# Routing links over four steps in place of two, and GpSimd's row norms behind the split of the maxima

### What does this kernel compute?

```python
x = x + attn(layernorm(x), wq, wk, wv, wo, bo)      # softmax(q k^T / sqrt(8)) v, 16 heads
flat = layernorm(x).reshape(T, D)                   # T = 8192, D = 128
probs = softmax(flat @ router_w.T)
topk_p, topk_i = top_k(probs, 2)
topk_w = topk_p / max(topk_p.sum(-1), 1e-9)
combine = zeros((T, E)).at[rows, topk_i].add(topk_w)
for e in range(E):                                  # E = 8
    out += square(relu(flat @ w_fc[e].T)) @ w_proj[e].T * combine[:, e]
out += square(relu(flat @ shared_fc.T)) @ shared_proj.T
x = x + out
```

### What was edited?

For the first five of the eight groups the 30 links stand over four steps instead of two and a bit: links 2 to 29 come behind the row maxima of heads 12 to 15 of the group's first step and heads 0 to 3 and 12 to 15 of the three steps that follow. The count on TensorE with its copy comes one step later for these groups, and the scatters of their batches two steps later. The last three groups keep their places. In each step GpSimd now begins with the outgoing norm, after a wait for the last part of the split maxima (batch t - 1), and the incoming norm follows it.

```diff
--- before.py
+++ after.py
@@ -366,14 +366,32 @@
         def flat(a):
             return a.rearrange("p b q d -> p (b q d)")
 
-        LINK_SLOT = {0: 0, 1: 1, 25: 28, 26: 29, 27: 30, 28: 31, 29: 32}
-        LINK_SLOT.update({n: n + 4 for n in range(2, 25)})
+
+        FREE = [step * H + h for step in range(U) for h in (0, 1, 2, 3, 12, 13, 14, 15) if step * H + h >= 6]
+        EVEN_SLOT = {0: 0, 1: 2}
+        EVEN_SLOT.update({n: FREE[n - 2] for n in range(2, LINKS)})
+        LATE_SLOT = {0: 0, 1: 1, 25: 28, 26: 29, 27: 30, 28: 31, 29: 32}
+        LATE_SLOT.update({n: n + 4 for n in range(2, 25)})
+        EVEN = GROUPS - 3
+
+        def link_slots(g):
+            return EVEN_SLOT if g < EVEN else LATE_SLOT
+
+        def count_at(t):
+            for g in range(GROUPS):
+                if t == U * g + 2 * U + (2 if g < EVEN else 1):
+                    return g
+            return None
+
+        def scatters_at(t):
+            return [b for b in range(B) if t == b + 2 * U + (4 if b // U < EVEN else 2)]
 
         def links_at(t, h):
             found = []
             for g in range(GROUPS - 1):
                 s = (t - (U * g + 2 * U)) * H + h
-                found += [(g, n) for n in sorted(LINK_SLOT) if LINK_SLOT[n] == s]
+                slots = link_slots(g)
+                found += [(g, n) for n in sorted(slots) if slots[n] == s]
             return found
 
         def batch_scattered(eng, b):
@@ -605,14 +623,17 @@
                 pool.tensor_tensor(rows[:, b % RR, :, 0:D], centred2[:, :, :],
                                    rstd2[:, :].unsqueeze(2).broadcast_to([P, QB, D]), ALU.mult).then_inc(xn2_ready, 1)
 
+
             for t in range(FIRST, DRAIN):
+                wait(pool, m_lo_ready, min(t, B))
+                normalise_out(t - 4)
                 for n in range(len(X_GROUPS)):
                     if X_GROUPS[n][1] == t + 3:
                         rstd_in(n)
                 normalise_in(t + 3)
-                normalise_out(t - 4)
                 qk_lo(t + 2)
-                scatter(t - 10)
+                for b in scatters_at(t):
+                    scatter(b)
             normalise_out(B - 2)
             scatter(DRAIN - 10)
             normalise_out(B - 1)
@@ -813,8 +834,8 @@
                         concT_use(t)
                     if h == AT["route"] and on(t - 4):
                         route(t)
-                    if h == AT["count"] and t % U == 1 and 0 <= (t - 9) // U < GROUPS:
-                        count((t - 9) // U)
+                    if h == AT["count"] and count_at(t) is not None:
+                        count(count_at(t))
                     if h == AT["wo"] and on(t - 3):
                         project_o(t)
                     if h == AT["q"] and on(t + 2):
@@ -1013,8 +1034,8 @@
                         xn2T_copy(t)
                     if h == AT["concT"] and on(t - 3):
                         concT_copy(t)
-                    if h == AT["count"] and t % U == 1 and 0 <= (t - 9) // U < GROUPS:
-                        counts_copy((t - 9) // U)
+                    if h == AT["count"] and count_at(t) is not None:
+                        counts_copy(count_at(t))
                     if h == AT["route"] and on(t - 4):
                         logits_copy(t)
                     if h == ACT_AT["o"] and on(t - 2):
```

### What did one profiled run look like?

One profiled execution on the slowest core, in us unless ns is written; L12 is line 12 of the kernel. 1 busy time (PEld: TensorE's weight loads), 2 busy tenths in 40 slices (PEclk: granted clock), 3 DMA queues, 4 the chain that ended last, 5 costly groups with the idle time before them and its releaser, 6 DMA issues.

```text
span 907.5 us, 22242 instructions
## 1 busy us (share of the span) xinstructions
PE 843.2 (93%) x7696; PEld 573.4 (63%) x7696; DVE 732.7 (81%) x1786; ACT 575.4 (63%) x1164; POOL 502.8 (55%) x615
## 2 busy tenths in 40 slices
PE   2779999999999999999999788999999999999995
PEld 1324454444444454444444577999999999999985
DVE  6769999999999999998996567677777777777672
ACT  2148888888888888878888533545545545545441
POOL 6222344375666767676555566055555555555497
PEclk9999999999999999999999998999999999999998
DMA  6666454566555555555530014345545555553387
GB/s 185 131 134 154 119 121 109 117 164 141 132 132 125 132 121 140 121 139 131 140 98 29 26 59 160 98 144 160 167 147 163 165 148 165 161 151 118 99 264 224
DMA packets 108357, 123.28 MB, mean 136 GB/s; under 512 B 13463, under 2 KB 81175, under 8 KB 108247
## 3 DMA queue, kind: packets, MB, share of 16 engines
q1 hardware_dynamic: 99158, 102.70, 43.4%
q0 software_dynamic: 9088, 19.15, 6.2%
HBM read 69.91 MB, written 51.00 MB: 133 GB/s over the span
## 4 chain that ended last, share of the span: by engine, by line
PE 50%; DVE 21%; POOL 13%; issue 10%; DMA 2%; SPq 1%; ACT 1%; POOLq 0%; DVEq 0%; ACTq 0%
PE ps_s L847 11%; DVE neg_max L1112 11%; PE ps_o L721 6%; PE ps_st L863 6%; PE ps_o L863 6%; PE ps_turn L863 5%; PE ps_s L687 5%; PE ps_st L847 3%; POOL slot_rows L557 3%; POOL row_place L635 2%; PE ps_shared L829 2%; PE ps_st L710 2%; POOL x_all L640 1%; POOL qk_place L590 1%; DMA place<-mT 1%
## 5 line engine op out<-in xcount | busy, mean ns | idle before, releaser
L1112 DVE TENSOR_REDUCE neg_max<-ps_s 128x2 f32<-128x512 f32 x512 | 335.7, 675 | 27.6 <-PE ps_s L687 25.3
L923 ACT ACTIVATE prob_place<-ps_st 128x512 f32<-128x512 f32 x512 | 292.9, 601 | 56.9 <-PE ps_st L710 51.0
L626 POOL DMA_INDIRECT pair_rows<-y,mark_row x156 | 149.8, 960 | 141.2 <-DVE mark_row L1299 77.1
L687 PE MATMUL ps_s<-k_place,place 48*128 48x256 bf16 x1024 | 184.3, 283 | 30.4 <-DVE neg_max L1112 13.5
L710 PE MATMUL ps_st<-place,k_place 51*128 51x256 bf16 x1024 | 180.1, 276 | 1.9 <-ACT prob_place L923 1.4
L991 ACT ACTIVATE k_place<-prob_place 128x512 f32<-128x512 f32 x148 | 93.3, 631 | 125.1 <-DVE prob_place L1282 116.4
L687 PEld LDWEIGHTS ps_s<-k_place,place 48*128 48x128 bf16 x1024 | 65.9, 95 | 136.9 <-issue 60.3
L557 POOL DMA_INDIRECT slot_rows<-row_place,choice_row x128 | 126.4, 988 | 39.8 <-issue 35.2
L721 PE MATMUL ps_o<-prob_place,v_aug 128*32 128x256 f32 x2048 | 145.9, 392 | 0.0
L1282 DVE TENSOR_SCALAR prob_place<-ps_s 128x512 f32<-128x512 f32 x165 | 113.8, 691 | 11.6 <-PE ps_s L847 7.1
L590 POOL TENSOR_TENSOR qk_place<-qk_place 128x512 bf16<-128x512 f32 x32 | 37.0, 1157 | 154.2 <-ACT qk_place L962 114.5
(11 more groups left out here) (166 smaller groups left out, 1404.0 us busy)
## 6 DMA issues: line engine op xcount, KB each, us to landing
k_parts<-qk_place SPq DMA_DIRECT2D x96, 128.0 KB
place<-q_parts SPq DMA_DIRECT2D x64, 192.0 KB, 4.0
k_place<-k_parts SPq DMA_DIRECT2D x64, 192.0 KB, 4.6
place<-slot_rows SPq DMA_DIRECT2D x39, 272.0 KB, 3.2
place<-in_w_fc SPq DMA_DIRECT2D x39, 256.0 KB, 3.2
place<-in_w_proj SPq DMA_DIRECT2D x39, 256.0 KB, 2.7
row_place<-pair_rows SPq DMA_DIRECT2D x32, 256.0 KB, 3.2
q_parts<-qk_place SPq DMA_DIRECT2D x32, 192.0 KB
```

The lines of the kernel that those rows point to most:

```text
L626: pool.indirect_dma_start(out=pair_rows, out_offset=bass.IndirectOffsetOnAxis(mark_row[:, j % V, q:q + 1], 0), in_=y[:, j % V, q, :], in_o ...
L687: done = pe.matmul(ps_s[S_BANK[h]][:, q, :], q_stack[part, b % U, h // 2, q * P:(q + 1) * P], k_stack[part, b % U, h // 2, :], start=True, ...
L923: act.activation(probs[:, other(h) % 8, :, :], ps_st[h % 2][:, :, :], ACT.Exp, scale=SCALE).then_inc(exp_done, 1)
L1112: dve.tensor_reduce(neg_max[:, b % 2, :, h], ps_s[S_BANK[h]][:, :, :], AX.X, ALU.max, negate=True).then_inc(max_done, 1)
```

### How fast was the old version?

| what | before |
|---|---|
| device time, median of 3 runs | 908.48 us (908.17 to 910.67) |
| profiled execution, its own time | 909.27 us |
| its span | 907.5 us |
| TensorE busy (PE) | 843.2 us, 93% |
| VectorE busy (DVE) | 732.7 us, 81% |
| ScalarE busy (ACT) | 575.4 us, 63% |
| GpSimd busy (POOL) | 502.8 us, 55% |
| mean granted clock | 0.987 |

### Faster or slower?

Run time went down by 1.4%.

The change takes the kernel from 909.58 us (median of 4 runs, 908.17 to 912.02) to 896.91 us (median of 4, 895.90 to 899.29). The ratio is 0.9856, 95% interval 0.9835 to 0.9877: 13 us faster. The span of the profiled execution is 895.0 us, against 907.5.

A forecast was written before the change was run, and what follows sets the result against it. VectorE bounds attention steps with links, TensorE those without. Per group, 2.3 us from levelling plus up to 1.5 from collisions, less crowding, leaves 1.8 us; 9 us over five groups gives 899.5 us, range 893 to 906.

The forecast's parts named there:

- The links cost time only where VectorE is full: Attention steps: per group, two steps with links last 30.55 us, VectorE busy 30.21; two without last 27.45, TensorE busy 27.12.
- TensorE's 13.7 us is the floor: Attention steps without routing links: TensorE sets the time, 13.7 us per step, while VectorE waits for scores.
- VectorE would need 13.9 us per step: Links spread over four steps: 1.2 us on top of 12.7 per step, a group 55.7 us in place of 58.0.
- a second saving of up to 1.5 us per group: First and last heads: links and split miss GpSimd's norming, two or three collisions of 0.5 us per group.
- The slow link and the slow split: VectorE in attention steps: link 0.72 us against 0.20 elsewhere, last split 0.69, while GpSimd norms; norming behind the split avoids it.
- Crowding in the first four heads: Split, statistics and links together, and three score banks, give back part of the saving; 1.8 us net per group remains.
- The other side: GpSimd's wait delays norming and scatters, crowded heads stall score banks: 0.3 us in each of 32 steps, 918 us; slower 0.09.
- The late groups and the end stay: Outside the five changed groups: the late groups, the expert stage and the end keep their time.

### Why was the prediction right, and where its sizes were off?

The main cause of the measured 13 us (909.58 to 896.91) is that in two of every four attention steps VectorE was the limit and in the other two TensorE was, and that the change makes TensorE the limit in all four. Two things lower VectorE below TensorE's 13.9 us per step: the 30 routing operations stand evenly, at heads where VectorE has slack, and they and the split of the maxima no longer run while GpSimd holds them up. In the twenty steps of the five groups that were changed, the profiled execution went from 290.91 to 278.38 us, 12.5 us less. About 2.1 us of that are clock: before, TensorE had half its clock in two stretches of 3.4 us in these steps, and after in none. Whether the change did that stays open. The other 10.4 us are the change's. With the clock's share taken out, the even links alone shortened the twenty steps by about 7.6 us and GpSimd's order alone by about 4.7; together it was 10.4, some 1.9 less than their sum, because TensorE's floor ends the gain. That crowding the links costs time by itself was shown with links in pairs at heads nearly free of GpSimd: the twenty steps took 287.54 us with the pairs in two steps of a group and 278.43 us with the same pairs in four.

**The links cost time only where VectorE is full.** Right. The steps before the first routing link last 13.86 us on the mean, the steps with links after the change 13.84 in the last three groups. In the first two they last 14.0, where VectorE also takes the statistics of incoming rows and is busy for 13.86 us of every second step.

**TensorE's 13.7 us is the floor.** Right in kind and small in size. The pair of steps it was read from had one of 13.35 us, directly behind a long link step, and one of 14.08. In steps that follow their like the floor is 13.86. In the twenty steps after the change TensorE is busy 276.85 of 278.38 us.

**VectorE would need 13.9 us per step, so the even links would save 2.3 us per group.** The load was sized too high: 267.75 / 20 = 13.4 us of busy time per step. The 4.7 us put on the links held the collisions in them, and its base of 12.7 us per step came from steps that had a stretched split too. The forecast then named the collisions a second saving of up to 1.5 us per group; VectorE's busy time fell by (278.70 - 267.75) / 5 = 2.2 us per group.

**The slow link and the slow split both ran while GpSimd normed rows, and GpSimd's new order would cure that.** Right for the split, a misreading for the link. The last split (0.69 us) ran against the end of the incoming norm and takes 0.18 us after the change. The link of 0.72 us, at 383.37, ran against GpSimd's third part of q and k, 382.86 to 384.01, which stands where it stood. With GpSimd's order alone the same link still took 0.73 us. It takes 0.22 us after the change because it was moved to another head. That the forecast put this saving down to the order and still came out near is luck.

**Crowding in the first four heads would give part back, leaving 1.8 us per group, 9 us in all.** This is the term that was mis-sized. Without the clock's share the groups gained 1.3, 1.4, 2.6, 2.5 and 2.6 us, 10.4 in all. The last three reach 55.3 to 55.4 us, four times the floor of 13.86, so crowding gave nothing back there; the first two stay 0.5 and 0.9 us above it. Links, split and statistics stand together at heads 0 to 3, and there VectorE had waited: 0.30 and 0.33 us at heads 0 and 3 of the last step without links before. It had also waited 0.27 and 0.42 us at heads 9 and 11, and yet these are the worse heads for links. With the links at heads 4 to 11, just as even over the steps, the kernel took 910.47 us, 1.0009 of the time before. There VectorE ran from head 4 to the residual addition at the end of the step, 9.5 us, without a gap, and yet idled 0.28 and 0.40 us at the start of the next. That slack is not carried from one step into the next fits this, as there are only three score banks, but it is argued and not shown. How much of that loss is place and how much meetings with GpSimd stays partly open. With GpSimd's old order in both, moving the links from heads 12 to 15 and 0 to 3 to heads 4 to 11 made the twenty steps 9.2 us longer, of which about 1.3 us are clock and at most 5.6 us can be VectorE's extra busy time.

**The other side: GpSimd's wait would push its norms and scatters against TensorE and the third part.** It did not. GpSimd waits 89.6 us in all for the last split between 60 and 520 us, but its wait ahead of the third part shrank from 92.0 to 46.2 us, and the four steps ahead of the first link kept their length (55.45 us before and 55.44 after). GpSimd's order without any move of the links made the kernel faster, 902.80 us.

**The late groups and the end stay.** Right within about 1.5 us: the first 139.0 us became 140.6, and what stands behind the twenty steps went from 477.6 us to 476.1. The two cancel. Over all the kernels run here the same start took 138.3 to 141.0 us, 139.0 to 140.2 with GpSimd's old order and 138.3 to 141.0 with the new one.

The total of 899.5 us was 2.6 us too high, inside the range of 893 to 906. Most of that miss is the clock's share, which no term of the forecast held: it had 9 us, and the change's own part is about 10.4.

### What carries over to other kernels?

When two engines take turns at the limit, look at busy time stage by stage: work that fills one engine in some steps costs little or nothing in the steps where it idles, and the gain ends where the other engine's floor is reached (here 13.86 us per step, read from steps without the work). Look at the place within the step as well: the same even links gained 13 us at one set of heads and nothing at another. Where the same small operation takes 0.2 us at one place and 0.7 at another, look for what another engine runs at that moment, and move one of the two; read which operation it is before you move it, and count that saving once. And compare the granted clock of the two windows before you put their whole difference down to the change: here about 2 us of 12.5 were clock.

### What did the runs show of the hardware?

Some small VectorE operations that meet a GpSimd operation don't run slower, they wait for its end. With the links at heads 4 to 11, three stretched links ended 0.08 us behind the GpSimd operation in which they began, and took 0.53 to 0.73 us in place of 0.21. The Trainium skill, "SBUF — State Buffer", section "Who interferes with whom", says the same: a VectorE instruction with two SBUF inputs contends with a GpSimd instruction that reads SBUF, the port pair that they share is an exclusive lock, and a `tensor_reduce` on trn2 never contends. This trace agrees. In the same kernel a routing reduction began inside a GpSimd operation that ran from 394.58 to 395.19 us, and took its plain 0.20 us; the two rows are from the timelines of GpSimd and VectorE:

```profile
394.58 0.61 POOL L593 TENSOR_TENSOR centred<-x_all,mv 128x256 f32<-128x256 f32 x1
```

```profile
394.78 0.20 DVE L1190 TENSOR_REDUCE top_prob<-prob 128x8 f32<-128x64 f32 x1
```

An operation with one input can wait as well. In the kernel before, a copy of 128x16 numbers took 0.73 us in place of 0.16 and ended at 399.33 us, 0.02 behind GpSimd's third part (398.15 to 399.31):

```profile
398.60 0.73 DVE L1202 COPY row_place<-code 128x16 f32<-128x16 f32 x1
```

One kind of GpSimd operation did not block, though by that rule it would: it reads SBUF, and the link has two SBUF inputs. The measurement decides. In the kernel before, the two rows below are from the timelines of GpSimd and VectorE. The power runs from 393.36 to 394.07 us, and the link that began inside it took its plain 0.15 us.

```profile
393.36 0.71 POOL L603 TENSOR_TENSOR rstd<-rstd,minus_half 128x2 f32<-128x2 f32 x1
```

```profile
393.62 0.15 DVE L1186 TENSOR_TENSOR one_number<-top_prob 128x8 f32<-128x8 f32 x1
```

With the links at heads 4 to 11, a link on 128x64 numbers that began at 394.04 us, inside a power of 1.01 us on 128x4 numbers (393.50 to 394.51), took its plain 0.21 us too. The power works on two or four numbers per partition. No run tells whether its small operand is the reason.
